# A matrix exponential whose degree-ten series is nested in the cube instead of evaluated by Horner's rule

**Trace summary.** One profiled execution on the slowest core, in us unless ns is written; L12 is line 12 of the kernel. 1 busy time (PEld: TensorE's weight loads), 2 busy tenths in 40 slices (PEclk: granted clock), 3 DMA queues, 4 the chain that ended last, 5 costly groups with the idle time before them and its releaser, 6 DMA issues.

```text
span 2937.9 us, 39118 instructions
## 1 busy us (share of the span) xinstructions
PE 2586.6 (88%) x12534; PEld 1298.8 (44%) x12534; DVE 2056.5 (70%) x4263; ACT 1665.5 (57%) x3091; POOL 1218.6 (41%) x1354
## 2 busy tenths in 40 slices
PE   7889899999999998899999997867888888888865
PEld 4555433333333332688888886722222222222212
DVE  7689689889889880111111115728999999999997
ACT  4631466666667668433333334347867767768662
POOL 4330122222223122000000008528888879888885
PEclk9999999999999999999999998988779798797777
DMA  6676323323323301255555537535657566566563
GB/s 212 192 172 192 109 41 62 61 41 64 59 41 68 55 20 36 93 200 198 193 192 189 192 118 233 161 79 150 159 153 183 144 176 177 152 176 165 151 172 93
DMA packets 219944, 390.96 MB, mean 133 GB/s; under 512 B 56777, under 2 KB 156748, under 8 KB 214748
## 3 DMA queue, kind: packets, MB, share of 16 engines
q1 hardware_dynamic: 213596, 371.66, 46.7%
q0 software_dynamic: 6144, 16.82, 1.8%
HBM read 304.61 MB, written 83.79 MB: 132 GB/s over the span
## 4 chain that ended last, share of the span: by engine, by line
PE 50%; DVE 22%; issue 9%; ACT 7%; POOL 6%; DMA 2%; POOLq 0%; SPq 0%; ACTq 0%; DVEq 0%
PE ps L1762 48%; DVE hh L1735 8%; DVE mp L1540 5%; DVE ps L1722 3%; POOL Ch L954 3%; ACT Pt L1108 1%; DVE ps L1537 1%; POOL yg L863 1%; DMA dA<-step_rows 1%; ACT dA L1304 1%; PE ps L1960 1%; PE ps L1984 1%; DMA yg<-expert_out,slot 0%; DVE zs L1744 0%; ACT te L1254 0%
## 5 line engine op out<-in xcount | busy, mean ns | idle before, releaser
L1108 ACT ACTIVATE Pt<-ps 128x512 f32<-128x512 f32 (+3 forms) x1280 | 593.4, 539 | 245.6 <-PE ps L1762 243.6
L1540 DVE TENSOR_REDUCE mp<-ps 128x1 f32<-128x512 f32 (+3 forms) x1152 | 641.8, 595 | 35.9 <-PE ps L1762 29.9
L954 POOL TENSOR_TENSOR Ch<-hh,Cb 128x1024 f32<-128x1024 f32 x256 | 605.0, 2364 | 45.2 <-DVE hh L1735 45.2
L1762 PE MATMUL ps<-qk 99*128 99x512 bf16 (+7 forms) x2560 | 582.8, 353 | 37.2 <-ACT Pt L1108 16.7
L1735 DVE TENSOR_TENSOR_SCAN hh<-dA,hst,ps 128x512 f32<-128x512 f32 x384 | 470.3, 1259 | 0.0
L830 POOL TENSOR_SCALAR_AFFINE_SELECT Pt<-Pt 128x128 f32<-128x128 f32 x512 | 146.7, 296 | 719.5 <-ACT Pt L1108 709.2
L1762 PEld LDWEIGHTS ps<-qk 96*128 96x128 bf16 (+1 forms) x2560 | 214.0, 98 | 499.5 <-DVE mp L1540 213.3
L1304 ACT ACTIVATE dA<-dA,A 128x512 f32<-128x512 f32 x512 | 338.4, 713 | 151.9 <-DMA dA<-step_rows 149.3
L1722 DVE TENSOR_TENSOR ps<-ps,Bb 128x512 f32<-128x512 f32 x512 | 325.2, 679 | 64.3 <-PE ps L1762 63.0
L1590 DVE TENSOR_TENSOR yb<-ps,b2b 128x256 f32<-128x256 f32 x78 | 33.1, 425 | 459.0 <-PE ps L1762 459.0
L863 POOL DMA_INDIRECT yg<-expert_out,slot x64 | 61.6, 962 | 587.9 <-SPq L468 569.4
(11 more groups left out here) (289 smaller groups left out, 2986.6 us busy)
## 6 DMA issues: line engine op xcount, KB each, us to landing
dA<-step_rows SPq DMA_DIRECT2D x256, 512.0 KB, 4.6
we<-in_experts SPq DMA_DIRECT2D x39, 2052.0 KB, 7.8
qk<-qk_parts SPq DMA_DIRECT2D x192, 128.0 KB, 4.8
qk_parts<-q SPq DMA_DIRECT2D x32, 384.0 KB, 3.0
expert_out<-yb SPq DMA_DIRECT2D x39, 257.0 KB, 8.9
expert_in<-zero SPq DMA_DIRECT2D x39, 256.0 KB, 4.8
xg<-expert_in SPq DMA_DIRECT2D x39, 256.0 KB, 2.7
step_rows<-dt SPq DMA_DIRECT2D x128, 64.0 KB, 3.4
```

The lines of the kernel that those rows point to most:

```text
L954: pool.tensor_tensor(Ch[:, k % 6, :, :], hh[:, k % HRING, :, :], Cb[:, par:par + 1, :].broadcast_to([P, 2, CH]), ALU.mult).then_inc(s_Ch, 1)
L1108: act.activation(Pt[:, n % PRING, q0:CH], ps[:, 4 + n % SRING, q0:CH], ACT.Exp, scale=SCALE).then_inc(s_exp, 1)
L1540: ins = dve.tensor_reduce(part, slot[:, 0:plain], AX.X, ALU.max)
L1762: return pe.matmul(o, lhsT, rhs, start=start, stop=stop, **kw)
```

**Timings so far.**

| | before |
|---|---|
| profiled execution | 2939.59 us, span 2937.9 us |
| TensorE, weight loads | 2586.6 us (88%), 1298.8 us (44%) |
| VectorE | 2056.5 us (70%) |
| ScalarE | 1665.5 us (57%) |
| GpSimd | 1218.6 us (41%) |
| chain that ended last | TensorE 50%, VectorE 22%, issue 9%, ScalarE 7%, GpSimd 6% |

**Computes.**

```python
xn = _layernorm(x, axis=-1)
x = x + _L0_attn_ref(xn, ...) + _L0_ffn_ref(xn, ...)     # causal attention, 16 heads of 16 | experts
...
def _L0_ffn_ref(x, ...):
    ...
    moe = jnp.einsum('besd,bse->bsd', eo, wdense)        # two of eight experts for each row
    rot = expm(gens[0])                                  # gens: 3 x 256 x 256
    for i in range(1, NROT):
        rot = rot @ expm(gens[i])
    nonabel = moe @ rot
    g = jax.nn.sigmoid(jnp.concatenate([abel, nonabel], axis=-1) @ mix_w + mix_b)
    return residual + abel * (1.0 - g) + nonabel * g
```

**Patch.** The series is written as I + X + X^2/2 + X^3/6 (I + X/4 + X^2/20 + X^3/120 (...)), so three nested products with the cube take the place of nine with X. At the end of the first stage TensorE now forms X^2, the transpose of X^2/2, and the transpose of the cube; in the maxima pass it forms the three nested products. GpSimd forms the parts I + X/a + X^2/b that are added: the linear parts in the fifth chunk of the first stage, the square parts at its end, and the sums at the start of the second stage, between which its two memsets of the attention stacks are placed. The ten scaled identities in bfloat16 become one, and three empty places stand ahead of the series in the pass.

```diff
@@ -52,6 +52,7 @@
 FULL = ROWS + 3
 MASKED = -1e30
 TAYLOR = 10
+NEST = (TAYLOR - 1) // 3
 INNER = 2 * D
 KI = INNER // P
 NS = 16
@@ -69,7 +70,6 @@
 BIG = [P, TPC, D]
 NQ = NS // 4
 YW = D + 1
-SPLIT = 8
 TWICE = 2
 DEEP = 3
 
@@ -285,7 +285,9 @@
         gb = sb("gb", [P, NROT, KD, D], at=m1)
         er = sb("er", [P, NROT, KD, D], at=m1)
         et = sb("et", [P, NROT, KD, D], at=m1)
-        kid = sb("kid", [P, TAYLOR, KD, D], BF16, at=m1)
+        unit = sb("unit", [P, 1, KD, D], BF16, at=m1)
+        qa = sb("qa", [P, NROT, KD, D], at=m1)
+        qb = sb("qb", [P, NROT, KD, D], at=m1)
         nrm = sb("nrm", [P, 8], at=m1)
         nri = sb("nri", [P, 8], I32, at=m1)
         X1 = sb("X1", [P, NT // 2, D], at=m1)
@@ -343,7 +345,7 @@
         n3 = sb("n3", [HG * TPC, CPB, 3, P], BF16, at=m2)
         nr = sb("nr", [HG * TPC, P], at=m2)
         zero = sb("zero", [P, 1, D], at=m2)
-        sb("gap", [P, 1056], at=m2)
+        sb("gap", [P, 1056 + 768], at=m2)
         qk0 = sb("qk0", [P, 2, HG, S], BF16, at=m2)
         qk1 = sb("qk1", [P, 2, HG, S], BF16, at=m2)
         vg = sb("vg", [P, 2, QT, HG, 32], at=m2)
@@ -422,7 +424,7 @@
         c_dve, c_act, c_pool, s_const = sem("c_dve"), sem("c_act"), sem("c_pool"), sem("s_const")
         s_x, s_w, s_g = [sem(f"s_x{i}") for i in range(2)], sem("s_w"), sem("s_g")
         s_nrm, s_scaled = sem("s_nrm"), sem("s_scaled")
-        s_hor, s_hev, s_mir, s_mie, s_sqp, s_sqe, s_fin, s_fev = (sem(n) for n in ("s_hor", "s_hev", "s_mir", "s_mie", "s_sqp", "s_sqe", "s_fin", "s_fev"))
+        s_hor, s_hev, s_nest, s_mir, s_mie, s_sqp, s_sqe, s_fin, s_fev = (sem(n) for n in ("s_hor", "s_hev", "s_nest", "s_mir", "s_mie", "s_sqp", "s_sqe", "s_fin", "s_fev"))
         s_var, s_std, s_xn = sem("s_var"), sem("s_std"), sem("s_xn")
         s_x2h = sem("s_x2h")
         s_bagd, s_bag = sem("s_bagd"), sem("s_bag")
@@ -759,7 +761,7 @@
             po.mark(pool.memset(idf[:, :], 0.0))
             po.mark(pool.memset(idb[:, :], 0.0))
             po.mark(pool.memset(mask_q[:, :], 0.0))
-            po.mark(pool.memset(kid[:, :, :, :], 0.0))
+            po.mark(pool.memset(unit[:, :, :, :], 0.0))
             pool.memset(ones_s[:, :], 1.0).then_inc(s_const, 1)
             po.settle()
             for m in (idf, idb):
@@ -768,10 +770,23 @@
             pool.affine_select(out=mask_q[:, :], in_=mask_q[:, :], compare_op=ALU.is_ge, fill=MASKED, base=0,
                                pattern=[[-1, P]], channel_multiplier=1).then_inc(s_const, 1)
 
-            for k in range(TAYLOR):
-                pool.affine_select(out=kid[:, k, :, :], in_=kid[:, k, :, :], compare_op=ALU.not_equal,
-                                   fill=float(k + 1), base=0, pattern=[[P, KD], [-1, D]],
-                                   channel_multiplier=1).then_inc(s_const, 1)
+            po.mark(pool.affine_select(out=unit[:, 0, :, :], in_=unit[:, 0, :, :], compare_op=ALU.not_equal,
+                                       fill=1.0, base=0, pattern=[[P, KD], [-1, D]], channel_multiplier=1))
+
+            def flat(t):
+                return t[:, :, :, :].rearrange("p g k n -> p g (k n)")
+
+            ones_of = unit[:, :, :, :].rearrange("p a k n -> p a (k n)").broadcast_to([P, NROT, KD * D])
+
+            def linear_part(j, out):
+
+                po.link(pool.tensor_scalar(flat(out), flat(er), 1.0 / (3 * j + 1), None, ALU.mult))
+                po.link(pool.tensor_tensor(flat(out), flat(out), ones_of, ALU.add))
+
+            def square_part(j, out):
+
+                po.link(pool.tensor_scalar(flat(qb), flat(ga), 2.0 / ((3 * j + 1) * (3 * j + 2)), None, ALU.mult))
+                po.link(pool.tensor_tensor(flat(out), flat(out), flat(qb), ALU.add))
 
             po.mark(pool.memset(onet[:, :], 1.0))
             po.link(pool.memset(tri[:, :], 1.0))
@@ -789,14 +804,37 @@
                 pool.wait_ge(s_ac, n + 2)
                 pool.wait_ge(s_adot, n)
                 pool.tensor_tensor(abm, ABc[:, :, :], mixw[:, 0:1, :].broadcast_to(BIG), ALU.mult).then_inc(s_abm, 1)
+                if n == 4:
+                    pool.wait_ge(s_scaled, 2)
+                    linear_part(2, gt)
+                    linear_part(1, qa)
+            pool.wait_ge(s_hev, NROT)
+            square_part(2, gt)
+            square_part(1, qa)
             stage_end(pool, 1)
 
 
             pool.memset(zero[:, :, :], 0.0).then_inc(s_zero, 1)
             pool.wait_ge(s_zero, 2)
-            for par in range(2):
-                pool.memset(ks[par][ROWS:FULL, :, :], 1.0).then_inc(s_stack, 1)
-                pool.wait_ge(s_stack, par + 1)
+
+            def add_part(j, out, part):
+
+                for g in range(NROT):
+                    pool.wait_ge(s_hev, (3 + NEST - 1 - j) * NROT + g + 2)
+                    pool.tensor_tensor(out[:, g, :, :], out[:, g, :, :], part[:, g, :, :], ALU.add).then_inc(s_nest, 1)
+                pool.wait_ge(s_nest, (1 + NEST - j) * NROT)
+
+            pool.wait_ge(s_hev, 2 * NROT + 1)
+            pool.tensor_tensor(flat(et), flat(et), ones_of, ALU.add).then_inc(s_nest, NROT)
+            po.link(pool.tensor_tensor(flat(ga), flat(ga), flat(er), ALU.add))
+            po.link(pool.tensor_tensor(flat(ga), flat(ga), ones_of, ALU.add))
+            add_part(2, et, gt)
+            pool.memset(ks[0][ROWS:FULL, :, :], 1.0).then_inc(s_stack, 1)
+            pool.wait_ge(s_stack, 1)
+            add_part(1, et, qa)
+            pool.memset(ks[1][ROWS:FULL, :, :], 1.0).then_inc(s_stack, 1)
+            pool.wait_ge(s_stack, 2)
+            add_part(0, er, ga)
             po.link(pool.memset(vg[:, :, :, :, HS:32], 0.0))
             po.link(pool.memset(vg[:, :, :, :, HS:HS + 1], 1.0))
 
@@ -1047,22 +1085,28 @@
 
             abel_gate(NC - 1)
 
-            def horner(k):
-                for g in range(NROT):
-                    act.wait_ge(s_hor, (TAYLOR - k) * NROT + g + 1)
-                    act.activation(er[:, g, :, :], ps[:, 4 + g, :].rearrange("p (k n) -> p k n", k=KD), ACT.Copy,
-                                   scale=1.0 / k).then_inc(s_hev, 1)
-
-            horner(TAYLOR)
+            def take_series(step, g, out, scale=1.0):
+                act.wait_ge(s_hor, step * NROT + g + 1)
+                act.activation(out[:, g, :, :], ps[:, 4 + g, :].rearrange("p (k n) -> p k n", k=KD), ACT.Copy,
+                               scale=scale).then_inc(s_hev, 1)
+
+            take_series(0, 0, ga, 0.5)
+            take_series(0, 1, ga, 0.5)
             act.wait_ge(s_top, 1)
             act.activation(sm[:, 2, :], sm[:, 1, :], ACT.Exp).then_inc(s_tex, 1)
-            for k in range(TAYLOR - 1, SPLIT - 1, -1):
-                horner(k)
+            take_series(0, 2, ga, 0.5)
+            for g in range(NROT):
+                take_series(1, g, et, 2.0)
             stage_end(act, 1)
 
 
-            for k in range(SPLIT - 1, 0, -1):
-                horner(k)
+            act.wait_ge(s_hor, 3 * NROT)
+            act.activation(et[:, :, :, :], er[:, :, :, :], ACT.Copy, scale=1.0 / TAYLOR).then_inc(s_hev, 1)
+            for g in range(NROT):
+                take_series(2, g, gb)
+            for j in range(NEST - 1, -1, -1):
+                for g in range(NROT):
+                    take_series(3 + NEST - 1 - j, g, et if j else er, 1.0 / ((3 * j + 1) * (3 * j + 2) * (3 * j + 3)))
             def turned(i, g):
                 act.wait_ge(s_mir, i * NROT + (g + 1))
                 act.activation(et[:, g, :, :], ps[:, 4 + g, :].rearrange("p (k n) -> p k n", k=KD), ACT.Copy).then_inc(s_mie, 1)
@@ -1765,7 +1809,7 @@
                 return ps[:, bank, m * D:(m + 1) * D]
 
 
-            pe.wait_ge(s_const, 5 + TAYLOR)
+            pe.wait_ge(s_const, 5)
 
             def norms():
 
@@ -1776,20 +1820,31 @@
                         last = mm(half(4 + g // 2, g % 2), ones_s[:, :], gb[:, min(g, NROT - 1), k, :], k == 0, k == KD - 1)
                 last.then_inc(s_nrm, 1)
 
-            def horner(k, g):
-
-                b = 4 + g
-                if k < TAYLOR:
-                    pe.wait_ge(s_hev, (TAYLOR - 1 - k) * NROT + g + 1)
+            def series_product(g, left, right):
+
                 for m in range(KD):
-                    mm(half(b, m), idb[:, :], kid[:, k - 1, m, :], True, False)
-                    if k == TAYLOR:
-
-                        last = mm(half(b, m), idf[:, :], er[:, g, m, :], False, True)
-                    else:
-                        for j in range(KD):
-                            last = mm(half(b, m), gb[:, g, j, m * P:(m + 1) * P], er[:, g, j, :], False, j == KD - 1)
+                    for j in range(KD):
+                        last = mm(half(4 + g, m), left[:, g, j, m * P:(m + 1) * P], right[:, g, j, :], j == 0, j == KD - 1)
                 last.then_inc(s_hor, 1)
+
+            def second_power(g):
+                series_product(g, gb, er)
+
+            def second_power_turned(g):
+                pe.wait_ge(s_hev, g + 1)
```

(36 more changed lines are left out.)

**Effect.** About level: a run takes 0.45% more time than it did.

| | before | after |
|---|---|---|
| median, same chip | 2939.70 us (8 runs) | 2953.11 us (2949.75 to 2955.92, 8 runs) |
| ratio to before | 1 | 1.0045 (95% interval 1.0034 to 1.0056) |
| profiled execution | 2939.59 us, span 2937.9 us | 2953.92 us, span 2952.1 us |
| TensorE busy | 2586.6 us | 2568.3 us |
| VectorE busy | 2056.5 us | 2080.0 us |

The kernel became slower by 0.45%, about 13 us. TensorE did 18 us less work in the trace, and VectorE was busy for 23.5 us more although it had the same 4263 instructions. Most of the loss stands in that pair of numbers. The profile counts the time that an operation is held by another engine as part of its duration, and VectorE's operations were held longer, in two places that add up to 23.4 of the 23.5 us.

What follows compares the result with a forecast made beforehand. VectorE was taken to bound both the opening stage, through its splitting of q and k, and the first maxima pass. 12 us of delay less 9 us of gain made +3 us, 2942 us, range 2930 to 2954 us.

Steps and rivals of the forecast that it cites:

- The mechanism: Opening stage: GpSimd's two-input operations hold VectorE's SBUF operations back, as a subtraction taking 2.73 us instead of 0.70 suggested.
- The fifth chunk: Opening stage, VectorE's splitting of q and k: four GpSimd operations totalling 10.4 us were to delay it by 6 us.
- The end of the stage: Behind the routing exponential, where VectorE computes expert slots: four GpSimd operations totalling 10.4 us, counted as 6 us of delay.
- The first maxima pass: Second stage: about 25 us of TensorE work leaves, but VectorE bounds the pass near 97 us; net gain 9 us.
- the 97%: First maxima pass: VectorE, busy 93.6 of 107 us, was to fill the pass as in its last stretch, giving 97 us.
- The building of ten identities: GpSimd's building of the scaled identities goes, but it lies before the first data arrive; no gain was counted.
- GpSimd's sums and fills in the pass: First maxima pass: waits on GpSimd's additions, sharing its queue with two long memsets, were to take about 1 us off the gain.

**Why it became slower, and where the prediction was right and wrong.**

The main cause: in the first stage GpSimd's eight new operations stop VectorE, whose SBUF operations are on the path there. With all eight left out the kernel took 2927.64 us, 10 us less than before the change; with them it took 2953.11 us. Left out one set at a time, the four in the fifth of the stage's eight chunks were worth 12.3 us, and the four at the end of the stage 7 us of device time and 10.2 us in the trace.

**The mechanism was forecast, and it held.** The prediction argued from one VectorE subtraction of 2.73 us beside a GpSimd addition of 2.42 us that GpSimd's two-input operations would hold VectorE's. The trace after shows six such waits in a row in the fifth chunk, of 2.45 to 4.19 us, where the operations alone take 0.43 or 0.69 us. It is narrower and wider than the prediction had it. Narrower, because with eleven fills of constants in place of the four operations of the fifth chunk, and GpSimd busy for 17 us with them, the subtractions stayed at 0.69 us: an operation with two SBUF inputs waits for a GpSimd operation that reads SBUF, not for one that only writes. Wider, because it doesn't take two inputs on either side: the casts, with one input, waited too (4.19 us behind a GpSimd multiplication by a constant, 0.84 us among fills), and so did a cast of eight elements. The Trainium skill, SBUF — State Buffer, section "Who interferes with whom", states both halves: two SBUF inputs contend with GpSimd operations that read SBUF and not with those that only write, and casts in a two-port mode contend with any. The measurements agree, with the numbers just given.

**The fifth chunk was put at 6 us and cost 13.** Two things were mis-sized. The GpSimd operations were priced at 10.4 us for four, and took 14.8 us: the one with a scalar was priced by a copy's rate at 1.6 us and took 4.11 us, more than the addition of two tensors of the same size (3.15 us). And of the 10.4 us the prediction counted 6 as delay, without a reason. Little overlapped: the four VectorE operations held by these four waited for 12.0 of their 14.8 us, one at a time between two of GpSimd's, and the period from one copy of the router's logits to the next went from 18.45 to 31.63 us.

**The end of the stage was put at 6 us and cost 11.** Again the operations were priced at 10.4 us and took 15.0 us, and VectorE's routing operations waited three times, 10.4 us less their own half microsecond, and a fourth time for 0.4 us. The rest of that stretch, 0.9 us, remained without these four operations. It is TensorE's clock, a term that the prediction didn't have: the two matmuls that count the rows of each expert took 2.06 us at a granted clock of 0.50, after TensorE had idled twice for 2.8 and 2.9 us, where before the change they took 1.12 us at 1.00, after 0.8 us of idling.

**The first maxima pass was put at 9 us of gain and gave 6.4.** The prediction had it fall from 107 to 97 us, less 1 us for waits on GpSimd, since VectorE is busy for 94 us of it and had been busy for 97% of its last stretch. That VectorE bounds it held, so that TensorE's saved work, put at 25 us, came back only in part. What failed is the 97%: VectorE fills 92% of 102.1 us. Of the 8.3 us that it idles, 5.0 us follow three bursts of four fp32 matmuls that took 3.6 us each at a granted clock of 0.50 to 0.54, the lower level of 1.2 GHz; behind one of the twelve bursts at the full clock, of 1.89 to 1.97 us, it never waited for more than 0.6 us. Over the whole pass the granted clock fell from 0.94 to 0.83, and the same 160 score matmuls took 59.6 us instead of 52.1, and the squarings' matmuls 14.8 us instead of 11.3. That is why TensorE's busy time fell by 11.6 us only, while the matmuls taken out are about 24 us at the full clock (an estimate from the rows: 42 groups of one identity and two fp32 matmuls at 0.98 us, less nine bursts of 1.89 us). In the 12.2 us before the last of the three bursts TensorE had been busy for 9.2 us, and had otherwise mostly waited for VectorE to free a bank.

The longer idling at the barrier, 9.9 us instead of 3.9, behind which the pass ran at 0.50 for its first 9.9 us, explains little of this. In the kernel without the eight operations it was 4.3 us, and the pass still took 101.7 us, with the same three bursts at 2.8 to 3.7 us and 4.3 us of VectorE's waits behind them. So the slow bursts come with the new series in the pass. No run changed them alone.

**The rest of the forecast.** The building of ten identities left GpSimd's queue, 10.2 us of which 1.2 remain, and no gain can be shown from it: VectorE began on the first rows of x at 9.11 us before and at 9.33 us after, and made its fifth copy of the logits at 123.20 us before and at 120.99 to 122.93 us in five traces of the changed kernel and its variants, which are alike up to there. GpSimd's sums and fills in the pass delayed TensorE once, by 0.2 us, not by the 1 us that was allowed for. The sum came to +3 us, no real change, with a range up to 2954 us; the time was 2953.11 us, 0.9 us inside the range, and a change of 13 us where the likeliest outcome was named as none. So the mechanism was right and the sizes were not; that the time still lies in the range is owed to its width and partly to luck. Both delays were put too low, by 7 and 5 us, and the gain too high by 3. Against these 15 us, 3.7 us fell elsewhere in the profiled pair, where nothing was forecast: -2.1 us ahead of the fifth chunk, about the spread of the variants there, +1.0 us behind it and -2.6 us behind the pass, whose cause stays open. With the measured sizes it adds up: 13.2 + 11.2 - 6.4 - 3.7 = 14.3 us against 14.2 us between the two spans.

**What to carry to other kernels.**

An idle GpSimd isn't free capacity where VectorE works from SBUF on the critical path: count up to the full length of each GpSimd operation as a VectorE wait there, since the two alternate (here 12.0 of 14.8 us and 10.2 of 15.0 us became waits). Beside a VectorE that reads PSUM such work left VectorE's operations at their length, so place it in such a stretch, which here was the very next stage. And if a new operation has no row in the trace, don't price it by a cheaper-looking relative: the multiplication by a constant was dearer here than the addition of two tensors. Last, TensorE work taken out of a stretch that VectorE bounds comes back in part only, and the matmuls that stay can get a lower granted clock: the pass here went from 0.94 to 0.83.

**What the runs showed of the hardware.**

- GpSimd's multiplication by a constant took 4.11 us for 128x1536 fp32 where it didn't have to wait itself (4.41 us where it met a VectorE operation already running), its addition of an fp32 and a bf16 tensor 3.15 us (3.43 us with both fp32), and a fill 1.38 us.
- A VectorE cast of 128x8 took 3.93 us beside GpSimd, where it takes 0.17 us alone, and eight small scans with one operand in PSUM waited not at all.
- A two-input VectorE operation of 128x32 behind GpSimd's multiplication of 4.1 us was let go 3.1 us after that one's start, in three traces; casts behind the same multiplication waited to its end. Why isn't shown.
- The wait goes both ways: fills that met casts took 1.54 us instead of 1.38.
- A burst of four fp32 matmuls of 128x256 took 1.89 us at a granted clock of 1.00 and 3.62 us at 0.50.
- While GpSimd was busy for 14.19 of 16 us with SBUF additions and fills, VectorE's reductions from PSUM filled 15.21 of the same 16 us.
